# Cross attention and mixture of experts stepped by tiles of 128 tokens, with row sums from the value matmul and gates from a tanh

## The edit

The cross attention of tile 0 runs ahead of that of tile 1. The value matrix has 16 further columns, the head masks, so that the product with the unnormalized weights also gives the row sums; VectorE's reduction goes. The turned weights go to two banks and out in two copies. The expert section runs in 18 steps (expert, tile), each with four hidden products of 128x128 into one bank, one silu and four products back; tile 0 is up to two experts ahead (`STEPS`). Tile 1's projection, turn and gate product stand between the first expert steps. The two chosen gates are (1 + tanh((l - l') / 2)) / 2, from glog and gsum = -(sum of the chosen two logits) / 2, where the exponential of the logits less their maximum, its sum and a reciprocal were. Tile 0's last layernorm stands ahead of tile 1's last sum on VectorE. The filler products in this part are 5, 2 and 3 in place of 8, 5 and 2.

```diff
 SLICES = NE + 1
+STEPS = [(0, 0), (1, 0)] + [(e + 2 * (1 - u), u) for e in range(SLICES - 2) for u in (0, 1)] + [(SLICES - 2, 1), (SLICES - 1, 1)]
+LEAD = 3
+HIDDEN_BANKS = (0, 6, 7, 1)
+DOWN_BANKS = ((2, 5), (3, 4))
 EPS = 1e-5
...
         vrow = sb("vrow", [P, D])
-        vblk = sb("vblk", [P, 4, D])
+        vblk = sb("vblk", [P, 4, D + H])
         x4T, x5T = sb("x4T", [P, Q]), sb("x5T", [P, Q])
...
         gexp, gates = sb("gexp", [P, NU, NE]), sb("gates", [P, NU, NE])
-        act_h = level_mem(0, [2, FC, Q])
+        act_h = level_mem(0, [LEAD + 1, FC, P])
         moe = hq_mem(4 * Q, [2, NU, D])
...
             pool.wait_ge(vrow_ready, 1)
-            pool.tensor_tensor(vblk[:], vrow[:, None].broadcast_to([P, 4, D]), vmask[:], ALU.mult).then_inc(kv_blk, 1)
+            pool.tensor_tensor(vblk[:, :, 0:D], vrow[:, None].broadcast_to([P, 4, D]), vmask[:], ALU.mult).then_inc(kv_blk, 1)
+            pool.tensor_copy(vblk[:, :, D:D + H], vmask[:].rearrange("p c (h d) -> p c h d", d=HD)[:, :, :, 0]).then_inc(kv_blk, 1)
             for half in range(2):
...
             for u in range(NU):
-                act.wait_ge(cs_sub, u + 1)
-                do(pc[:, u], pc[:, u], ACT.Exp).then_inc(cp_ready, 1)
-                act.wait_ge(cpT_ps, u + 1)
-                do(pT[:, :, u * P:(u + 1) * P], tiles(bank[u]), ACT.Copy).then_inc(cpT_sb, 1)
+                if u == 1:
+                    act.wait_ge(cs_sub, 2)
+                    do(pc[:, 1], pc[:, 1], ACT.Exp).then_inc(cp_ready, 1)
+                    act.wait_ge(coT_ps, 1)
+                    do(catt[:, 0:P], bank[0][:, 0:P], ACT.Copy).then_inc(co_ready, 1)
+                else:
+                    act.wait_ge(cs_sub, 1)
+                    do(pc[:, 0], pc[:, 0], ACT.Exp).then_inc(cp_ready, 1)
+                for half in range(2):
+                    act.wait_ge(cpT_ps, 2 * u + half + 1)
+                    do(pT[:, 2 * half:2 * half + 2, u * P:(u + 1) * P], tiles(bank[6 * u + half][:, 0:2 * P]),
+                       ACT.Copy).then_inc(cpT_sb, 1)
             act.preload_act_table(ACT.Silu)
-            for u in range(NU):
-                act.wait_ge(coT_ps, u + 1)
-                do(catt[:, u * P:(u + 1) * P], bank[6 + u][:, 0:P], ACT.Copy).then_inc(co_ready, 1)
+            act.wait_ge(coT_ps, 2)
+            do(catt[:, P:Q], bank[1][:, 0:P], ACT.Copy).then_inc(co_ready, 1)
             act.wait_ge(x5T_ps, 1)
-            do(x5T[:], bank[4][:, 0:Q], ACT.Copy).then_inc(x5T_sb, 1)
-            for n in range(2 * SLICES):
-                e, half = divmod(n, 2)
-                if n == 4:
-                    act.wait_ge(gsub_ready, 1)
-                    do(gexp[:], glog[:], ACT.Exp).then_inc(gexp_ready, 1)
-                    act.preload_act_table(ACT.Silu)
+            do(x5T[:, 0:P], bank[5][:, 0:P], ACT.Copy).then_inc(x5T_sb, 1)
+            def hidden(n):
                 act.wait_ge(h_ps, n + 1)
-                if e >= 2:
-                    act.wait_ge(e_ps, NU * (e - 1))
-                do(act_h[:, e % 2, 2 * half:2 * half + 2], tiles(bank[(0, 1, 6, 7)[n % 4]], Q),
-                   ACT.Silu).then_inc(h_act, 1)
+                if n > LEAD:
+                    act.wait_ge(e_ps, n - LEAD)
+                do(act_h[:, n % 4], tiles(bank[HIDDEN_BANKS[n % 4]]), ACT.Silu).then_inc(h_act, 1)
+            def gate_half(u):
+                act.wait_ge(gsub_ready, u + 1)
+                do(gexp[:, u], glog[:, u], ACT.Tanh, bias=gsum[:, u:u + 1]).then_inc(gexp_ready, 1)
+            hidden(0)
+            hidden(1)
+            act.wait_ge(x5T_ps, 2)
+            do(x5T[:, P:Q], bank[4][:, 0:P], ACT.Copy).then_inc(x5T_sb, 1)
+            hidden(2)
+            gate_half(0)
+            hidden(3)
+            hidden(4)
+            gate_half(1)
+            for n in range(5, len(STEPS)):
+                hidden(n)
         @block.vector
...
                                 ALU.subtract).then_inc(cs_sub, 1)
-            for u in range(NU):
-                dve.wait_ge(cp_ready, u + 1)
-                chain(V.tensor_reduce(csum[:, u], pc[:, u], AX.X, ALU.add))
-                chain(V.reciprocal(csum[:, u], csum[:, u]))
+            def attended_rows(u):
                 dve.wait_ge(co_ps, u + 1)
+                chain(V.reciprocal(csum[:, u], bank[5 - u][:, D:D + H]))
                 V.tensor_tensor(catt_tok[:, u].rearrange("p (h d) -> p h d", d=HD),
...
                                 csum[:, u, :, None].broadcast_to([P, H, HD]), ALU.mult).then_inc(co_scaled, 1)
-            for u in range(NU):
-                dve.wait_ge(res_ps[4], u + 1)
-                norm_stats(5, (u,), in_own_bank(2))
-            for u in range(NU):
-                norm_apply(5, u, (u,), in_own_bank(2), x5)
-            dve.wait_ge(gate_ps, 1)
-            chain(V.tensor_copy(glog[:], tiles(bank[5][:, 0:NU * NE], NE)))
-            for u in range(NU):
+            def logits(u):
+                dve.wait_ge(gate_ps, u + 1)
+                chain(V.tensor_copy(glog[:, u], bank[5 - u][:, 0:NE]))
                 other = glog[:, u, None].broadcast_to([P, NE, NE])
...
                 V.tensor_tensor(gge[:, u], other, mine, ALU.is_ge)
-                V.tensor_tensor(ggt[:, u], other, mine, ALU.is_gt)
-            chain(V.tensor_reduce(gtop[:], glog[:], AX.X, ALU.max))
-            V.tensor_tensor(glog[:], glog[:], gtop[:, :, None].broadcast_to([P, NU, NE]),
-                            ALU.subtract).then_inc(gsub_ready, 1)
-            flat = gge[:].rearrange("p n a c -> p n (a c)")
-            chain(V.tensor_tensor(flat, flat, before[:, None].broadcast_to([P, NU, NE * NE]), ALU.mult))
-            chain(V.tensor_tensor(ggt[:], ggt[:], gge[:], ALU.max))
-            chain(V.tensor_reduce(rank[:], ggt[:], AX.X, ALU.add))
-            chain(V.tensor_scalar(rank[:], rank[:], 2.0, None, ALU.is_lt))
-            dve.wait_ge(gexp_ready, 1)
-            chain(V.tensor_tensor(gates[:], gexp[:], rank[:], ALU.mult))
-            chain(V.tensor_reduce(gsum[:], gates[:], AX.X, ALU.add))
-            chain(V.reciprocal(gsum[:], gsum[:]))
-            chain(V.tensor_tensor(gates[:], gates[:], gsum[:, :, None].broadcast_to([P, NU, NE]), ALU.mult))
-            for e in range(SLICES):
-                for u in range(NU):
-                    dve.wait_ge(e_ps, NU * e + u + 1)
-                    source = bank[2 + 2 * (e % 2) + u][:, 0:P]
-                    if e == 0:
-                        V.tensor_tensor(moe[:, 0, u], source, x5[:, u], ALU.add).then_inc(e_added, 1)
-                    else:
-                        dve.wait_ge(e_added, NU * (e - 1) + u + 1)
-                        V.scalar_tensor_tensor(out=moe[:, e % 2, u], in0=source, scalar=gates[:, u, e - 1:e],
-                                               in1=moe[:, (e - 1) % 2, u], op0=ALU.mult, op1=ALU.add).then_inc(e_added, 1)
+                chain(V.tensor_tensor(ggt[:, u], other, mine, ALU.is_gt))
+            def chosen(u):
+                flat = gge[:, u].rearrange("p a c -> p (a c)")
+                chain(V.tensor_tensor(flat, flat, before[:], ALU.mult))
+                chain(V.tensor_tensor(ggt[:, u], ggt[:, u], gge[:, u], ALU.max))
+                chain(V.tensor_reduce(rank[:, u], ggt[:, u], AX.X, ALU.add))
+                chain(V.tensor_scalar(rank[:, u], rank[:, u], 2.0, None, ALU.is_lt))
+                chain(V.tensor_tensor(gates[:, u], glog[:, u], rank[:, u], ALU.mult))
+                chain(V.tensor_reduce(gsum[:, u:u + 1], gates[:, u], AX.X, ALU.add))
+                V.tensor_scalar(gsum[:, u:u + 1], gsum[:, u:u + 1], -0.5, None, ALU.mult).then_inc(gsub_ready, 1)
+            def weights(u):
+                dve.wait_ge(gexp_ready, u + 1)
+                chain(V.scalar_tensor_tensor(out=gates[:, u], in0=gexp[:, u], scalar=1.0, in1=rank[:, u],
+                                             op0=ALU.add, op1=ALU.mult))
+                chain(V.tensor_scalar(gates[:, u], gates[:, u], 0.5, None, ALU.mult))
+            def added(n):
+                e, u = STEPS[n]
+                dve.wait_ge(e_ps, n + 1)
+                source = bank[DOWN_BANKS[u][e % 2]][:, 0:P]
+                if e == 0:
+                    V.tensor_tensor(moe[:, 0, u], source, x5[:, u], ALU.add).then_inc(e_added, 1)
+                else:
+                    dve.wait_ge(e_added, STEPS.index((e - 1, u)) + 1)
+                    V.scalar_tensor_tensor(out=moe[:, e % 2, u], in0=source, scalar=gates[:, u, e - 1:e],
+                                           in1=moe[:, (e - 1) % 2, u], op0=ALU.mult, op1=ALU.add).then_inc(e_added, 1)
             total = moe[:, (SLICES - 1) % 2]
-            for u in range(NU):
-                dve.wait_ge(e_added, NU * (SLICES - 1) + u + 1)
-                norm_stats(6, (u,), lambda t: total[:, t])
-            for u in range(NU):
-                norm_apply(6, u, (u,), lambda t: total[:, t], x6)
+            attended_rows(0)
+            dve.wait_ge(res_ps[4], 1)
```

(143 more changed lines are left out.)

## The program it belongs to

```python
# cross attention, 16 heads of 8
scores = jnp.einsum('bhqd,bhkd->bhqk', Q, K) / np.sqrt(DK)
scores = jnp.where(mask == 0, jnp.float32(-1e-09), scores)
att = jax.nn.softmax(scores, axis=-1)
x = jnp.einsum('bhqk,bhkd->bhqd', att, V)
...
return x @ wo.T + bo
...
# experts: hidden size 512, all eight are computed for every token
shared = jax.nn.silu(x_flat @ shared_w1.T) @ shared_w2.T
gate_logits = x_flat @ gate_w.T
top_k_gates, top_k_idx = jax.lax.top_k(gate_logits, 2)
top_k_gates = jax.nn.softmax(top_k_gates, axis=1)
...
h = jnp.einsum('td,ehd->teh', x_flat, experts_w1)
expert_out = jnp.einsum('teh,edh->ted', jax.nn.silu(h), experts_w2)
return shared + jnp.einsum('ted,te->td', expert_out, gates)
```

## Where the time went without the edit

| | |
|---|---|
| median of 3 runs | 164.52 us (163.49 to 165.65) |
| profiled execution | 164.25 us |
| its span, slowest core (7) | 162.4 us; the cores 158.2 to 162.4 us |
| TensorE, weight loads | busy 87%, 56% of the span |
| VectorE, ScalarE, GpSimd | busy 54%, 47%, 23% |
| mean granted TensorE clock | 0.976 to 0.994 of full speed by core; 0.987 in the slowest |

### Its profile

One profiled execution on the slowest core, in us unless ns is written; L12 is line 12 of the kernel. 1 busy time (PEld: TensorE's weight loads), 2 busy tenths in 40 slices (PEclk: granted clock), 3 DMA queues, 4 the chain that ended last, 5 costly groups with the idle time before them and its releaser, 6 DMA issues.

```text
span 162.4 us, 2947 instructions; the slowest of 8 cores (158.2 to 162.4 us)
## 1 busy us (share of the span) xinstructions
PE 141.9 (87%) x1102; PEld 91.1 (56%) x1102; DVE 87.7 (54%) x297; ACT 76.4 (47%) x154; POOL 37.7 (23%) x57
## 2 busy tenths in 40 slices
PE   0499799999998899779899899998878999999980
PEld 0236345667663355444235355754454899999970
DVE  0064349946559997375996841445954413221133
ACT  3048775759502637227556548621361485324310
POOL 8100067034451001169103349011002000000002
PEclk9999999999999999999999959999999999999998
DMA  5289700049999400000000000000000000000001
GB/s 119 48 268 295 316 2 6 0 146 326 313 321 387 176 0 4 0 0 0 0 4 7 1 2 2 4 4 0 0 0 0 0 2 4 0 0 0 4 2 32
DMA packets 2873, 11.34 MB, mean 70 GB/s; under 512 B 473, under 2 KB 1321, under 8 KB 2346
## 3 DMA queue, kind: packets, MB, share of 16 engines
q1 hardware_dynamic: 2570, 10.88, 20.4%
q10 hardware_dynamic: 288, 0.26, 0.5%
HBM read 10.98 MB, written 0.13 MB: 68 GB/s over the span
## 4 chain that ended last, share of the span: by engine, by line
PE 63%; DVE 16%; DMA 9%; issue 4%; POOL 3%; ACT 2%; SPq 1%; POOLq 0%; DVEq 0%
PE bank L1492 10%; PE bank L1474 10%; DMA s_pack_ffn<-in_pack_ffn 6%; PE bank L1001 5%; PE bank L1318 4%; DMA xT<-in_xT 3%; PE bank L1230 3%; PE bank L1297 3%; PE bank L1257 3%; POOL rstd L401 2%; PE bank L1033 2%; DVE x L686 2%; DVE stats L675 2%; PE bank L1075 2%; PE bank L1239 2%
## 5 line engine op out<-in xcount | busy, mean ns | idle before, releaser
L401 POOL TENSOR_TENSOR rstd<-var,minus_half 128x2 f32<-128x2 f32 (+1 forms) x12 | 7.5, 624 | 74.8 <-DVE var L680 74.6
L1001 PE MATMUL bank<-warm 128*128 128x512 bf16 x91 | 24.2, 383 | 0.0
L458 ACT ACTIVATE level_mem<-bank 128x512 f32<-128x512 f32 (+2 forms) x30 | 12.6, 435 | 19.3 <-PE bank L1474 17.0
L1492 PEld LDWEIGHTS bank<-experts,level_mem 128*128 128x128 f32 x144 | 18.6, 191 | 1.0 <-ACT level_mem L458 0.2
L1492 PE MATMUL bank<-experts,level_mem 128*128 128x128 f32 x144 | 18.9, 276 | 0.0
L1474 PE MATMUL bank<-x5T,experts 128*128 128x256 f32 x72 | 18.5, 382 | 0.0
L874 DVE CUSTOM_DVE_ANT_0 level_mem<-bank,s_pack_sel 128x512 bf16<-128x512 f32 (+1 forms) x32 | 16.4, 553 | 3.8 <-PE bank L1257 3.7
L984 DVE SCALAR_TENSOR_TENSOR hq_mem<-bank,gates,hq_mem 128x128 f32<-128x128 f32 x16 | 5.6, 350 | 18.3 <-PE bank L1492 18.3
L1001 PEld LDWEIGHTS bank<-warm 128*128 128x128 bf16 x91 | 8.5, 99 | 8.6 <-issue 0.9
L1474 PEld LDWEIGHTS bank<-x5T,experts 128*128 128x128 f32 x72 | 12.4, 191 | 1.5 <-ACT x5T L458 0.5
L458 ACT ACTIVATE decay_mem<-bank 128x896 f32<-128x896 f32 (+1 forms) x12 | 9.7, 823 | 4.7 <-PE bank L1297 3.5
(11 more groups left out here) (253 smaller groups left out, 269.9 us busy)
## 6 DMA issues: line engine op xcount, KB each, us to landing
experts<-in_w SPq DMA_DIRECT2D x3, 1536.0 KB, 18.0
s_pack_sel<-in_pack_sel SPq DMA_DIRECT2D x1, 1712.0 KB, 10.1
s_pack_ffn<-in_pack_ffn SPq DMA_DIRECT2D x1, 768.0 KB, 9.4
s_pack_cross<-in_pack_cross SPq DMA_DIRECT2D x1, 748.0 KB, 11.2
s_pack_lev<-in_pack_lev SPq DMA_DIRECT2D x1, 576.0 KB, 5.5
s_pack_mem<-in_pack_mem SPq DMA_DIRECT2D x1, 576.0 KB, 11.7
s_pack_out<-in_pack_out SPq DMA_DIRECT2D x1, 384.0 KB, 9.9
s_pack_bc<-in_pack_bc SPq DMA_DIRECT2D x1, 320.0 KB, 4.7
```

Source lines behind the costliest of these rows:

```text
L401: pool.tensor_tensor(rstd[:, k - 1, tt], var[:, k - 1, tt], minus_half[:, tt], ALU.pow).then_inc(rstd_ready[k - 1], 1)
L458: return nc.scalar.activation(out_, in_, func, **kw)
L1001: mmul(bank[free][:], warm[:, 0:P], warm[:], start=True, stop=True)
L1492: last = mmul(bank[2 + 2 * (e % 2) + u][:, 0:P], act_h[:, e % 2, c, u * P:(u + 1) * P], experts[:, e, FF + c * P:FF + (c + 1) * P], start= ...
```

## Timing with the edit

New time over old: 0.986, so faster.

| | before | after |
|---|---|---|
| median of 4 runs | 164.00 us (163.08 to 165.65) | 161.49 us (161.20 to 161.73) |
| ratio to before, 95% interval | | 0.986 (0.981 to 0.991) |
| profiled execution, span of its slowest core | 164.25 us, 162.4 us | 161.73 us, 159.9 us |
| mean granted clock by core | 0.976 to 0.994 | 0.973 to 1.000 |

The change makes the kernel about 2.5 us faster, 1.4%. The forecast was a saving of 3.2 us and 161.3 us. That 161.3 lies 0.2 us from the measured time is partly luck: the saving was forecast 0.7 us too large, and the kernel before, whose median over four runs is 164.00 and not 164.52 us, made up for 0.5 us of it.

The account below looks back on a forecast made before the run. TensorE was taken to bound the experts, a chain of short steps the part before. An earlier last product (2.6 us) plus a shorter tail (0.6) saves 3.2 us, giving 161.3 us, with 159.6 to 163.4 holding 8 times in 10.

Parts of the forecast that it names:

- The mechanism: Before and after the experts: the gain must come from an earlier start of the expert section and a shorter tail.
- the start of the experts: First expert products: begin near 122.1 us instead of 125.23, 3.1 us ahead, once tile 0 is normalized, turned and copied.
- the price of the expert section: Expert section: 0.4 us for narrower hidden products and some 0.3 us for tile 1's work moved in.
- the end: Tail: tile 0 is normalized ahead of tile 1's last sum, so one power, about 0.58 us, leaves it.
- the forecast's own sum: Whole kernel: last product 2.4 to 2.8 us earlier, entered as 2.6, plus 0.6 for the tail, 3.2 us saved.
- the shorter steps of cross attention: Ahead of the experts: no row-sum reduction, and tile 1's 0.60 us weight copy split into two of about 0.38.
- TensorE bounds the expert section: From the experts' start TensorE bounds; before, a chain of short steps does, while TensorE mostly waits or runs filler.
- the value product of tile 1: Cross attention: tile 1's weight copies done at 119.8 us, values out near 120.4.
- tile 0's layernorm: Ahead of the experts: runs beside tile 1's steps with one power of about 0.58 us instead of two, then apply 0.41.
- the table loads around the gates' exponential: Expert section, ScalarE: hidden, since ScalarE idles over 1 us per expert; nothing counted for removing them.
- The way to the slower side: Around the experts' start: clock falls to half or tile 1 stalls TensorE, some 4 us, 165.5 us; over 2% slower 0.06.
- The concern for the clock: Before the experts: fewer filler products let the granted clock fall to half for a stretch; part of the some 4 us risk.

## Afterwards

### Why the prediction was right, and which term was mis-sized

The forecast was 161.3 us, 3.2 us less than the 164.5 us it started from. Measured were 161.49 us against 164.00, which is 2.5 us less, ratio 0.986 (0.981 to 0.991). The mechanism held; the saving was smaller than forecast. That the time itself was met within 0.2 us is partly luck, since the kernel before ran 0.5 us faster than the forecast took it to be. By its three stretches the saving is 2.70 us at the start, less 0.77 us in the expert section, plus 0.48 us at the end, which is 2.4 us and so 0.8 us less than forecast. Of these, 0.4 lie in the start of the experts, 0.1 in the price of the expert section, and 0.1 in the end. The other 0.2 were in the forecast's own sum: 3.1 us less 0.7 us is 2.4 us, the low end of the 2.4 to 2.8 us that were given, and 2.6 us were put in.

The main cause of the gain is that the first hidden product waits for tile 0 alone, so tile 1's projection, layernorm and turn run behind products of the experts. With all of tile 1's steps put back ahead of the experts, and fillers in the wait, a core took 51.22 us from the first scores product of cross attention to its end; the changed kernel takes 48.95 us where the clock stays full, and the kernel before took 51.40. So it is 2.27 of 2.45 us that the experts begin on tile 0. This was measured with the shorter steps of cross attention in place; how much of it would be left with copies in one piece and more fillers was not run. The rest is a sum of small things: 0.48 us off the end, 0.29 us added by the narrow hidden products and what else changed within the section, and 0.04 us added at the start.

The claim that TensorE bounds the expert section and a chain of short steps the part before it was right: in the changed kernel TensorE has no gap from the first hidden product on, in steps of 0.89 us, and all that was gained came from when it starts and what follows its last product.

The start of the experts was to come 3.1 us earlier and came 2.70 us earlier. The term that was mis-sized is the value product of tile 1: it was put at 0.6 us behind ScalarE's last copy and took 1.03 us (118.98 to 120.01). The four double products need 1.08 us, and only 0.06 us of them lay ahead of the last copy's end, because the projection of tile 0 held TensorE until 118.92. Of the 0.44 us by which the hidden products came later than forecast, 0.36 were there once the values were out. Most of the rest is the hand-over from ScalarE's copy of tile 0's x5 to the first hidden product, 0.13 us, for which the forecast had nothing. The forecast took tile 0's layernorm to be ready by the time tile 1 was scaled, and it was: its power was done at 120.29 us and tile 1's scaling at 120.63. But a shorter value product would not have given all of the 0.36 us back: tile 0's normalization cannot start ahead of 120.29, so about 0.2 us is what it would give, an estimate from these rows.

The shorter steps were counted as part of the path, and by themselves did little. Row sums by the product, copies by halves and fewer fillers, put alone into the kernel before, moved the start by 0.12 us. Row sums taken out of the changed kernel cost 0.35 us. A shorter step pays where its tile is the one that is waited for, and not elsewhere.

The price in the expert section was put at 0.4 us for the narrower products and some 0.3 us for tile 1's moved work. From the first hidden product to the last weighted sum it was 32.59 us before, 32.88 with tile 1's steps put back ahead of the experts, and 33.36 in the changed kernel. So the two prices are 0.29 and 0.48 us, 0.77 where 0.7 was forecast; the second is tile 1's projection (0.22) and turn (0.26).

The end was to give 0.58 us by one of GpSimd's two powers less behind the last sum, and gave 0.48 us (2.57 to 2.09). With tile 0's last layernorm moved back it rose to 2.70 us.

That the table loads around the gates' exponential cost nothing was right. With exponential gates in the changed kernel (one run) ScalarE had four loads of 1.28 us among its silus, no product waited for them, and the 0.11 us that the products' stretch grew came from VectorE's logits. The Trainium skill, on its page "ScalarE: Activation LUTs" in the section "What ACT_TABLE_LOAD costs", gives about 1.28 us for the load and 1.38 us more for a drain; the trace agrees on the load (1.28 us) and shows no such drain on ScalarE, where load, exponential, load and the next silu follow within 2.82 us (124.39 to 127.21). The measurement decides.

The way to the slower side was that fewer fillers let the granted clock fall ahead of the experts, or that tile 1's steps stall TensorE at their start, at a cost of some 4 us. In the changed kernel neither came: the granted clock stayed at 1.00 there on all eight cores, and tile 1's steps took 0.48 us, their own length. The concern for the clock was sound all the same: with tile 1's steps ahead of the experts and no filler in the wait, TensorE was busy 0.11 and 0.13 us in two microseconds one after the other, the granted clock fell to 0.50 (1.2 GHz) on seven of eight cores, in that wait or up to 1.4 us behind the start of the experts, and the kernel took 165.94 us, 0.9% more than before. The fall cost 1.6 to 2.8 us by core. Seven fillers brought the kernel to 163.61 us. The Trainium skill says on its page "TensorE: Matmul & The Clock Gate", in "What's actually happening", that the throttled state is the default and that activity releases it. The two runs agree: the clock stayed at 1.00 through this part on all eight cores with the seven fillers, and on one without them. So the new order has a second merit, that the wait in which these seven fillers were needed is gone.

### What to carry to other kernels

When a long stretch is bound by one engine and the chain ahead of it handles two tiles in step, let the stretch begin on the first tile and feed the second tile's remaining steps into it: here that was 2.27 of 2.45 us, while shorter single steps gave 0.12 us in the old order. Measure from the first instruction that the change affects, core by core; a difference of 0.1 us is then plain, where spans of single cores scatter by 4 us. If a bound engine must wait, fill the wait or remove it, since its clock can fall and make the work behind it slower as well.

### What the hardware showed that was not expected

With tile 1's steps ahead of the experts and no fillers, seven cores lost the clock by a wait that core 1 passed at 1.00, although the work in it was the same: cores 1 and 2 were both busy 0.11, 0.13 and 0.54 us in three microseconds. On five of the seven the fall came 0.4 to 1.4 us after TensorE had begun the hidden products, so the cause lies ahead of the place where the trace shows the loss. A single core is no proof that a wait is harmless.

In the changed kernel all four cores of one die had a granted clock of 0.81 for some 4.5 us in the middle of the experts, where a step took 1.07 us in place of 0.89, and lost 0.74 us. The Trainium skill describes on the page "TensorE: Matmul & The Clock Gate", in "Seeing it yourself", a limit on peak current that takes a whole die to 13/16 when at least three of its cores run dense matmuls and holds it while the load lasts. Level and die agree; that it holds while the load lasts does not, since here it ended after 4.5 us, although TensorE stayed fully busy for more than 15 us after that, and the measurement decides. Three further kernels with the same order of steps in the expert section (row sums on VectorE, exponential gates, late last layernorms) had no such stretch on any of their eight cores in their profiled execution. So these steps do not bring it every time; what set it off is left open.
